# A gated convolution pair: where the blocks of seven slots stand in the order of images

### What is the reference?

```python
def qconv_cg(x, w, theta):                     # base = 64 // 4 = 16 channels
    yp = conv3x3(x[:, :base], w[:, :base])
    yr = conv3x3(x[:, base:], w[:, base:])
    d = sigmoid(2.0 * (yp - theta[None, :, None, None]))
    return yp + d * yr

h = relu(bn(qconv_cg(x, w_a, theta_a), gamma_a, beta_a, mean_a, var_a))
h = bn(qconv_cg(h, w_b, theta_b), gamma_b, beta_b, mean_b, var_b)
return relu(x + h)
```

### What was edited?

The two pairs of images with blocks of seven slots are the sixth and seventh of the eight pairs, where before they were the first two. The chunks in which images 0 and 1 are loaded follow the new blocks (9, 8 and 12 slots of image 0; 9 and 20 of image 1), and the filler matmuls at the start get 456 columns for 398. The a blocks number 58 before and after, 16 of them short.

```diff
--- before.py
+++ after.py
@@ -54,7 +54,7 @@
 
     a_slots = []
     for pair in range(B // 2):
-        size = SHORT if pair < SHORT_PAIRS else BLK
+        size = SHORT if 5 <= pair < 5 + SHORT_PAIRS else BLK
         for img in (2 * pair, 2 * pair + 1):
             a_slots += [[(img, t, size)] for t in range(0, SLOTS - size + 1, size)]
         if SLOTS % size:
@@ -375,14 +375,14 @@
             sp.dma_start(w_nat[0].rearrange("o i a b -> o (i a b)"),
                          w_a.rearrange("o i a b -> o (i a b)")).then_inc(w_landed[0], 16)
             sp.wait_ge(xpads_zero, 1)
-            load_x(sp, 0, 0, SHORT + 1, x_first[0], (0,))
-            load_x(sp, 0, SHORT + 1, 2 * SHORT + 1, x_second, (0,))
-            load_x(sp, 0, 2 * SHORT + 1, XS, x_landed[0])
+            load_x(sp, 0, 0, BLK + 1, x_first[0], (0,))
+            load_x(sp, 0, BLK + 1, 2 * BLK + 1, x_second, (0,))
+            load_x(sp, 0, 2 * BLK + 1, XS, x_landed[0])
             sp.wait_ge(xpads_zero, 2)
-            load_x(sp, 1, 0, SHORT + 1, x_first[1])
+            load_x(sp, 1, 0, BLK + 1, x_first[1])
             sp.dma_start(w_nat[1].rearrange("o i a b -> o (i a b)"),
                          w_b.rearrange("o i a b -> o (i a b)")).then_inc(w_landed[1], 16)
-            load_x(sp, 1, SHORT + 1, XS, x_landed[1])
+            load_x(sp, 1, BLK + 1, XS, x_landed[1])
             for img in range(2, X_IMGS):
                 load_x(sp, img, 0, XS, x_landed[img])
 
@@ -502,7 +502,7 @@
                 return to
 
             UNITS = 2 * TAPS * 3
-            SPARE = SHORT * PITCH - 1
+            SPARE = BLK * PITCH
 
             def unit(g, b, u):
 
@@ -621,15 +621,15 @@
                 img, s0, s1 = chunks[n]
                 if img == 1 and s0 == 0:
                     act.wait_ge(x_first[1], 32)
-                elif img == 0 and s0 == SHORT + 1:
+                elif img == 0 and s0 == BLK + 1:
                     act.wait_ge(x_second, 32)
-                elif s0 == (2 * SHORT + 1, SHORT + 1, 0)[min(img, 2)]:
+                elif s0 == (2 * BLK + 1, BLK + 1, 0)[min(img, 2)]:
                     act.wait_ge(x_landed[img % X_IMGS], 32 * (img // X_IMGS + 1))
                 nc.scalar.activation(split_chunk(x_hi, n), x_chunk(n), ACT.Copy).then_inc(xhi_ready, 1)
 
             act.wait_ge(xpads_zero, 1)
-            load_x(nc.scalar, 0, 0, SHORT + 1, x_first[0], (1,))
-            load_x(nc.scalar, 0, SHORT + 1, 2 * SHORT + 1, x_second, (1,))
+            load_x(nc.scalar, 0, 0, BLK + 1, x_first[0], (1,))
+            load_x(nc.scalar, 0, BLK + 1, 2 * BLK + 1, x_second, (1,))
             weights_odd(0)
             act.wait_ge(xcols_zero, 1)
             for c in range(2):
```

### What did one profiled run look like?

One profiled execution on the slowest core, in us unless ns is written; L12 is line 12 of the kernel. 1 busy time (PEld: TensorE's weight loads), 2 busy tenths in 40 slices (PEclk: granted clock), 3 DMA queues, 4 the chain that ended last, 5 costly groups with the idle time before them and its releaser, 6 DMA issues.

```text
span 435.3 us, 17328 instructions
## 1 busy us (share of the span) xinstructions
PE 427.1 (98%) x7826; PEld 422.9 (97%) x7826; DVE 245.3 (56%) x414; ACT 201.5 (46%) x340; POOL 31.2 (7%) x82
## 2 busy tenths in 40 slices
PE   8999999999999999999999999999999999999994
PEld 6999999999999999999999999999999999999993
DVE  5666546744754862673474475376366367436535
ACT  6765345534534653453453453353354355333323
POOL 6221000000000100000000000020100000000001
PEclk9999999999999999999999999999999999999998
DMA  8920016142425110510624241161622321012044
GB/s 172 193 59 4 15 37 124 35 92 51 89 47 114 25 27 2 99 35 19 124 48 78 50 99 39 40 121 25 122 49 50 78 49 38 14 27 50 4 96 94
DMA packets 119562, 27.57 MB, mean 63 GB/s; under 512 B 119360, under 2 KB 119360, under 8 KB 119488
## 3 DMA queue, kind: packets, MB, share of 16 engines
q1 hardware_dynamic: 117056, 25.99, 29.4%
q10 hardware_dynamic: 2112, 0.46, 0.5%
q0 software_dynamic: 320, 0.00, 0.0%
HBM read 13.60 MB, written 12.85 MB: 61 GB/s over the span
## 4 chain that ended last, share of the span: by engine, by line
PE 95%; ACT 1%; DMA 1%; DVE 1%; SPq 0%; issue 0%; ACTq 0%; DVEq 0%
PE acc L516 95%; DMA x<-in_x_dram 1%; SPq L347 0%; DVE mix L808 0%; ACT L641 0%; PE acc L462 0%; ACT x_hi L628 0%; DVE rows_out L856 0%; DVE rows_out L853 0%; ACT rows_out L688 0%; ACTq L358 0%; ACT mix L663 0%; DVE x L720 0%; ACT rows_out L686 0%; ACT probe L641 0%
## 5 line engine op out<-in xcount | busy, mean ns | idle before, releaser
L516 PE MATMUL acc<-x_lo,w_hi 32*128 32x456 f32 (+1 forms) x1392 | 249.4, 358 | 0.0
L516 PE MATMUL acc<-x_hi,w_hi 32*128 32x456 f32 (+1 forms) x1392 | 248.9, 358 | 0.4 <-ACT x_hi L628 0.4
L516 PE MATMUL acc<-x_hi,w_lo 32*128 32x456 f32 (+1 forms) x1392 | 248.7, 358 | 0.0
L516 PE MATMUL acc<-h_hi,w_lo 32*128 32x512 f32 x1152 | 240.8, 389 | 0.0
L516 PE MATMUL acc<-h_hi,w_hi 32*128 32x512 f32 x1152 | 240.8, 389 | 0.0
L516 PE MATMUL acc<-h_lo,w_hi 32*128 32x512 f32 x1152 | 240.8, 389 | 0.0
L516 PEld LDWEIGHTS acc<-x_hi,w_hi 32*128 32x128 f32 x1392 | 209.2, 183 | 1.2 <-ACT x_hi L628 0.7
L516 PEld LDWEIGHTS acc<-x_lo,w_hi 32*128 32x128 f32 x1392 | 209.5, 183 | 0.1
L516 PEld LDWEIGHTS acc<-x_hi,w_lo 32*128 32x128 f32 x1392 | 209.1, 183 | 0.3
L516 PEld LDWEIGHTS acc<-h_hi,w_hi 32*128 32x128 f32 x1152 | 182.3, 183 | 0.2
L516 PEld LDWEIGHTS acc<-h_hi,w_lo 32*128 32x128 f32 x1152 | 181.8, 183 | 0.1
(11 more groups left out here) (80 smaller groups left out, 159.3 us busy)
## 6 DMA issues: line engine op xcount, KB each, us to landing
out_dram<-rows_out SPq DMA_DIRECT2D x95, 126.0 KB, 2.6
x<-in_x_dram SPq DMA_DIRECT2D x28, 392.0 KB, 5.5
early<-in_x_dram SPq DMA_DIRECT2D x4, 112.0 KB, 3.9
out_dram<-rows_out SPq DMA_DIRECT2D x3, 112.0 KB, 2.6
x<-in_x_dram SPq DMA_DIRECT2D x3, 98.0 KB, 4.0
x<-in_x_dram SPq DMA_DIRECT2D x1, 294.0 KB, 3.9
x<-in_x_dram SPq DMA_DIRECT2D x1, 280.0 KB, 6.0
x<-in_x_dram SPq DMA_DIRECT2D x1, 196.0 KB, 4.0
```

What stands on the lines that cost most here:

```text
L516: return pe.matmul(sums(bank, blk), w[g * ROWS:(g + 1) * ROWS, tap], moving(blk, part, c, dx, g), start=(u == 0 and (alone or g == bank_gr ...
```

### What were the times without the change?

| | |
|---|---|
| time, median of 3 runs | 438.14 us (437.17 to 438.56) |
| profiled execution, its own time | 437.15 us |
| its span | 435.3 us |
| TensorE matmuls busy | 427.1 us (98%), 7826 of them |
| VectorE, ScalarE, GpSimd busy | 245.3, 201.5, 31.2 us |
| chain that ended last | TensorE 95% |
| TensorE's wait for a copy to `x_hi` | 0.4 us, once |
| granted clock of TensorE, mean | 0.995 |

### What happened to the run time?

Change in run time: +0.91%.

The changed kernel took 441.81 us (440.83 to 443.47) against 437.74 us for the kernel before on the same chip. The ratio is 1.0091, 95% interval 1.0073 to 1.0110, so the change costs about 4.0 us. The runs of both kernels fall into two levels some 1.4 us apart (before 437.05 to 437.33 and 438.14 to 438.57, after 440.83 to 441.16 and 442.45 to 443.47), and the change costs 3.7 to 3.9 us at either.

What follows compares the result with a forecast made beforehand. TensorE, busy 427.1 of 435.3 us, was taken to bound the kernel; 3.6 us lost early and 3.2 to 4.1 regained later cancel within half a microsecond, with 0.3 allowed at the start: 438.6 us, range 437.2 to 440.4.

Steps and rivals of the forecast that it cites:

- the first: Whole kernel: TensorE bounds it, so the change matters only in the speed of TensorE's steps and at the start.
- the sum: TensorE's steps: 3.6 us more in the first eight blocks, 3.2 to 4.1 us back later, cancelling within half a microsecond.
- The exchange of short blocks and long ones: First eight blocks become long, 3.6 us more; eight later ones become short beside second-layer blocks, 3.2 to 4.1 us back.
- The strongest case against: Mixed rounds: 512-column row groups set the pace, later short blocks give nothing back, about 442 us; slower overall had 0.27.
- The start: First chunks: larger copies, the fourth some 0.3 us later, and image 1's first chunk perhaps late; 0.3 us allowed in all.
- the wait of 0.4 us for the fourth chunk's copy: Start: copy comes some 0.3 us later, TensorE arrives 0.45 us later too, so the wait stays.

### Why was the prediction wrong?

- Forecast were 438.6 us (437.2 to 440.4), no measurable difference; measured were 441.8 against 437.7, slower by 0.91%. The main cause of the 4.0 us is the end of the list of blocks. The last first-layer block moved from place 99 to place 101 of 108, so that it stood in the round just ahead of its readers, and TensorE stopped twice, near 412 and 416 us: 2.9 us lost there beyond what the kernel before lost. With that block put back at place 99 and all else as changed, the kernel took 438.51 us, where the kernel before took 437.55 in the runs beside it (ratio 1.0016, interval reaching just to no change). With only the end of the list changed in the kernel before, it took 441.17 us against the same 437.55.
- The step that failed is the first: "the change matters in two places: the speed of TensorE's steps, and the start". There was a third, the end of the list, for which the sum had no term, and it cost 2.9 us. The list of blocks is made by a rule that looks at which first-layer blocks are done, and moving the short blocks, four to an image where long ones take three and a half, changes where the rule puts every later block. The prediction counted blocks and columns but didn't follow the list to its end. It could have: with the short pairs late, the list has placed 57 first-layer blocks by place 99, and not 58.
- The first hole: one row group takes the last first-layer block as the last of its round, and its last matmul for it starts at 410.81 us. VectorE's product and sum follow until 412.77, and ScalarE makes the high part from 412.90 to 413.48. Another row group was to begin the next round with the block that reads it, at about 412.4. TensorE stood for 0.71 us with all row groups idle, and for up to 1.3 us with some of them.
- The second hole: VectorE makes the low parts at the end of a round, behind the sums of all four blocks, and GpSimd then copies the edge rows for the edge block; TensorE waited for 1.24 us. With the low part made one block earlier this hole was gone, the loss at the end fell from 2.98 to 1.41 us, and the kernel took 440.81 us. The view of waits names no engine for this one. The Trainium skill, Perfetto Trace Analysis, "Identifying Dependency Chains", says that an instruction that waits on several engines may have further waits put into semaphore instructions ahead of it. The trace agrees: such an instruction stands in TensorE's queue from 414.93 to 417.76 us, GpSimd's copy, which raises the later of its two semaphores, ended at 417.72, and TensorE began at 417.82.
- The exchange of short blocks and long ones came out near the forecast, but for 0.7 us told in the last point. The early window of 10 us lost ten matmuls (198 to 188) and the late one of 20 us gained 22 (370 to 392). The strongest case against, that row groups with 512 columns pace the others and the kernel takes 442 us, gave nearly the measured time, but for a reason that did not occur: beside 512 columns at 0.233 us the short blocks ran at 0.180.
- The start was allowed 0.3 us, with the wait of 0.4 us for the fourth chunk's copy staying. That wait went: the copy ended 0.23 us later (10.27 to 10.50), and TensorE, whose blocks are longer, came later still. The first matmul of the first layer came 0.3 us later (6.41 to 6.73 us), behind weight transposes, untouched by the change, that took 1.28 us where they had taken 1.00. Over the profiles the first four blocks lost 1.8 to 3.0 us, and with old and new chunks alike some profiles ran at a slower pace there (in one the granted clock was 0.50 from 8 to 11 us), so the change's share can't be told.
- With the last first-layer block back in its place there remain 0.16%, about 0.7 us, with an interval from none to 0.32%. Steps lost between blocks 4 and 95 rose by 0.7 us (0.65 to 1.38), 0.5 us of it in the round that holds the first edge block, near 262 us; what caused it there was not taken apart.

### What carries over to other kernels?

Where a rule orders the work, a change of sizes changes the whole list: print both lists and compare them to the last entry before summing durations. Look at the tail above all, where the rule's margin between producer and reader is dropped because nothing is left to put between them; two places there cost 0.7% of a kernel that is otherwise bound by TensorE to 98%. And a producer that a short tail waits for should not stand at the end of a queue that is sorted for the steady state.

### What was not expected of the hardware?

Row groups keep their own pace, and so they don't stay in the program's order. In rounds that mix widths, matmuls of one row group began ahead of ones that the program issues up to 11 places earlier, for other row groups (matched by kind, and counted only where they were over 0.05 us apart), and each width kept its step: in the kernel before, medians of 0.182, 0.208 and 0.2315 us for 398, 456 and 512 columns. The Trainium skill, TensorE: Matmul & The Clock Gate, "The mechanism", says that matmuls start and end strictly in program order; for these row groups of unlike widths the measurement differs, and it decides. It is also why the exchange could be summed row group by row group.
